# Three edits to a two-step graph kernel: when a mean is taken, what the first product waits for, and how search passes are spread

## The chip, the cores and the metric

One core of one Trainium2 chip. The metric is the device time in microseconds, from the first to the last instruction of one launch, as a median of runs. The engines are PE (TensorE), DVE (VectorE), ACT (ScalarE), POOL (GpSimd) and SP (SyncE, which here only issues DMAs). A time such as 1236.90 is a place in the profiled execution, in us from its start.

## The reference, cut to what matters

```
h = relu(layernorm(x))                       # x: 4096 x 256
S = adj + eye;  Rf = S / rowsum;  Rb = S / colsum[:, None]
Xf, Xb, Xa = h, h, h;  Z = 0
for s in range(2):
    Q = Xa @ W1;  K = Xa @ W3                # W1, W3: 256 x 64
    logits = Q @ W2 @ K.T                    # 4096 x 4096
    A = softmax of logits over the entries of the nucleus (top-p, p = 0.9) of each row
    Xf = Rf @ Xf;  Xb = Rb @ Xb;  Xa = A @ Xa
    Z = Z + Xf @ U1[s] + Xb @ U2[s] + Xa @ U3[s]
out = x + layernorm(h + Z) * gamma + beta
```

All is float32. The nucleus of a row is found without a sort: a threshold on the exponentials is searched for, and the entries above it are kept.

## The kernel before, in words

Rows are cut into T = 32 tiles of 128. Everything of a step stays on chip except the adjacency matrix, which is streamed through a ring of four slots (adj_ring) in pieces of 4 x 128 x 128, eight pieces a row tile; SP refills a slot once PE and, in step 0, POOL have used it. Each engine runs one instruction queue in program order, and the order of the work is written out by hand; engines wait for each other on counting semaphores.

A step has these stages. *Projection*: eight groups of four tiles are transposed on PE (transpose_group) and projected (project) to keys and queries; ACT writes the high parts (high_parts), DVE the low parts (group_low, with k_done and q_done). The queries go through DRAM and come back tile by tile. *Mean of the keys*: ACT sums the keys as it writes them, DVE adds these sums (sum_keys), PE multiplies the result with the query weights (mean_weights), DVE copies that row (read_mean_row, L1020 to L1024) and takes, per tile, the mean logit of each row with one product (mean_of). ACT needs a tile's mean in the first of its search passes.

*A row tile in attend*: PE computes logits in two halves (logit_rows, two groups of 1024 columns each), DVE evacuates each half (evacuate) with the row's running extreme; behind the second half it sets negmax. ACT then runs search passes over the 4096 values (search_pass): pass 0 is the exponential with some 15 small operations behind it, odd passes sum the part above a point, even ones count signs and then choose the next point; five passes in step 0, seven in step 1. DVE then brackets the threshold (find_cut), isolates the last candidates and masks (mask); in step 0, between two of its parts, a callback runs that is read_adj(1) for the first tile. PE transposes the masked row (transposes), ACT copies the transposes (to_sbuf) and PE multiplies with the nodes (weighted). Beside it PE adds up adjacency tiles (adj_piece) in PSUM bank sx, which DVE reads (read_adj, sum_adj). Step 0 starts adjacency tiles 0 to 2 ahead of attend; between the halves of logits of tiles 0, 1 and 2 it places one piece of adjacency tile 0 each, and two pieces behind.

*The switch* lies between the steps, for all rows v = 0 to 31: PE transposes row v + 1 (value_rows, 4 transposes), waits for ACT's copy xt of row v (v_xt_ready), and multiplies row v with U1, U2 and U3 of both steps, three products r = 3v + j, alternately into the banks sx and acc (values). A product is held until the bank's reader of two products ago is done. Rows 0 to 15 (V_DVE) are evicted by DVE, two instructions per product (value_rows on DVE), rows 16 to 31 by ACT; POOL sums three parts and SP stores them to base_dram. Rows 0 to 5 have a half of logits of the next step's tiles 0 to 2 behind their products, which DVE evacuates too, and DVE takes two tiles' means a row. In rows 0 to 15 ACT does its one copy a row, and search passes of tiles 0 and 1 of step 1 from PASS_IN_V: two a row in rows 2 to 4 and one in row 5 for tile 0, one a row in rows 6 to 12 for tile 1. DVE searches tile 0's threshold behind row 15, and tile 1's in attend.

PE's queue at the head of the switch, from L929 on, reads:

```
pe.wait_ge(k_done, 2 * NGROUP)
pe.wait_ge(q_done, 2 * NGROUP)
pe.wait_ge(p_xt_ready, 4 * NGROUP)
mean_weights(1)
value_rows(0)
for v in range(T):
    values(v)
    if v < 2 * BUFS:
        logit_rows(1, v // 2, v // 2, 1, v % 2)
```

The mean goes to the bank acc, so values(0) waits for its reader (mean_row_read) before its first product.

Of the kernel before, what the change touches and what calls it, by code (L numbers as in the profile page):

```python
# [17 lines left out]
D = 256  # L18
# [42 lines left out]
PASS_AT = ((0, 2, 3, 4, 5), (0, 1, 2, 3, 4, 5, 6))  # L61
V_OUT = 6
# [31 lines left out]
PASS_IN_V = {v: tuple((0, k) for k in (2 * v - 4, 2 * v - 3) if k < PASSES[1]) for v in range(2, 6)}  # L94
PASS_IN_V.update({6 + k: ((1, k),) for k in range(PASSES[1])})


def build(nc, x, adj_t, W1T, W2, W3, U1, U2, U3, gamma, beta, out):
    ctx = ExitStack()
    with ctx:  # L100
# [109 lines left out]
        sx = ps("sx", [P, BANK])  # L210

# [341 lines left out]
        def _(act):  # L553
# [186 lines left out]
            for v in range(T):  # L740
                if v + 1 < T:
                    value_rows(v + 1)
                if v >= V_DVE:
                    values(v)
                else:
                    for u, k in PASS_IN_V.get(v, ()):
                        search_pass(1, u, u, k)
# [9 lines left out]
        def _(pe):  # L757
# [27 lines left out]
            def mean_weights(s):  # L785

                pe.wait_ge(key_summed, s + 1)
                nc.tensor.matmul(acc[:, 0:D], key_sum[:, :], wq_t, start=True, stop=True).then_inc(mean_full, 1)
# [87 lines left out]
            def values(v):  # L876
# [4 lines left out]
                if v == 0:  # L881
                    pe.wait_ge(mean_row_read, 2)
                for j in range(3):
# [10 lines left out]
                    ins.then_inc(v_full, 1)  # L894

# [14 lines left out]
            for u in range(BUFS):  # L910
                for half in range(2):
# [3 lines left out]
                    adj_piece(0, 0, 2 * u + half)  # L915
            for k in range(2 * BUFS, NPIECE):
                adj_piece(0, 0, k)
# [11 lines left out]
            pe.wait_ge(k_done, 2 * NGROUP)  # L929
            pe.wait_ge(q_done, 2 * NGROUP)  # L930
            pe.wait_ge(p_xt_ready, 4 * NGROUP)
            mean_weights(1)
            value_rows(0)
            for v in range(T):
                values(v)
                if v < 2 * BUFS:
                    logit_rows(1, v // 2, v // 2, 1, v % 2)
# [8 lines left out]
        def _(dve):  # L946
# [73 lines left out]
            def read_mean_row(s):  # L1020

                dve.wait_ge(mean_full, s + 1)
                v.tensor_copy(mean_row[:, :], acc[:, 0:D]).then_inc(mean_row_read, 1)
# [24 lines left out]
            for s in range(2):  # L1048
# [61 lines left out]
                def value_rows(r):  # L1110

                    for j, scale in enumerate((rinv, cinv, None)):
# [5 lines left out]
                        if j == 1:  # L1118
                            dve.wait_ge(mean_ready, T + r + 1)
# [318 lines left out]
                if s:  # L1438
                    for g in range(NGROUP):
                        group_low(1, g)  # L1440
                    sum_keys(1)
                    seq(v.memset(window[:, :, SEG:], 0.0))
                    read_mean_row(1)
                    for u in (0, 1):
                        mean_of(1, u)
                if s == 0:
                    for u in range(BUFS):
# [3 lines left out]
                        evacuate(u, u, 0)  # L1451
                        if u == 0:
                            read_mean_row(0)
                        mean_of(0, u)
                        evacuate(u, u, 1)
                    read_adj(0)
                    choose(0, 0, lambda: read_adj(1))
                    read_adj(2)
# [56 lines left out]
```

## Time and profile before

| | us |
|---|---|
| median of 3 runs | 3006.72 |
| lowest, highest of them | 2989.42, 3007.0 |
| the profiled execution's own time | 2989.35 |
| its span, first to last instruction | 2987.2 |
| PE busy | 2921.8 |
| DVE busy | 2591.3 |
| ACT busy | 2217.6 |

The profile is one execution; its busy times are sums over the span. A row of a view in order of time gives start, length, engine, line, operation, output and input with their shapes, the count of instructions merged in it, and in square brackets the idle time of the engine before it with what ended that. PEld is PE's weight load, which overlaps its matmuls; lengths of matmuls are modelled and hold their fill, so the distance between starts is the better measure. The granted clock is a share of 2.4 GHz; its two levels are 1.2 and 2.4.

### The profile page before, as it was taken

To read this page: it belongs to the slowest core of one execution; us is meant where nothing else is said; L and a number is where in the kernel's file an instruction comes from. 1 tells how busy PE (TensorE), PEld (TensorE's weight loads), DVE (VectorE), ACT (ScalarE), POOL (GpSimd) and SP (SyncE) were. 2 spreads that over 40 slices of the span, in tenths; PEclk is the share of its full clock that TensorE was granted. 3 is DMA by queue.
4 is the path that set the end of the run, shared out by engine and by line. 5 is a ranking of instruction groups with operands and counts; after the bars stand their busy time and mean duration, and the time that the engine had idled before them with its cause. 6 is when DMAs were issued, how large, how long until landed. Compare 5 with 4: busy or idle time off the path is not lost.

```text
span 2987.2 us, 40593 instructions
## 1 busy us (share of the span) xinstructions
PE 2921.8 (98%) x11978; PEld 2067.4 (69%) x11978; DVE 2591.3 (87%) x8090; ACT 2217.6 (74%) x3047; POOL 1046.9 (35%) x1519
## 2 busy tenths in 40 slices
PE   6899999999999998999999999999999999999999
PEld 4788888888888886544466666666666666666666
DVE  7798888888888887466399999999999999999996
ACT  5877888887788885484478787878778787878781
POOL 1754544555545440135113232232323232323223
PEclk9999999999999998999999999999999999999999
DMA  4221211111111110100111111111111111111110
GB/s 143 98 67 62 68 65 67 65 65 65 65 66 64 65 63 15 41 22 23 61 47 61 51 61 50 58 53 57 51 57 55 56 59 49 61 52 59 49 57 33
DMA packets 118024, 173.40 MB, mean 58 GB/s; under 512 B 13425, under 2 KB 52145, under 8 KB 117681
## 3 DMA queue, kind: packets, MB, share of 16 engines
q1 hardware_dynamic: 117248, 169.66, 17.2%
q14 instruction: 249, 2.03, 0.2%
q8 instruction: 95, 1.56, 0.2%
q10 hardware_dynamic: 432, 0.15, 0.0%
HBM read 157.17 MB, written 12.58 MB: 57 GB/s over the span
## 4 chain that ended last, share of the span: by engine, by line
PE 94%; ACT 2%; DVE 2%; issue 1%; DMA 0%; POOL 0%; SPq 0%; DVEq 0%; ACTq 0%; POOLq 0%
PE sx L814 44%; PE acc L837 29%; PE tr L826 7%; PE logits L801 4%; PE logits L800 4%; PE sx L892 2%; PE acc L892 2%; ACT dump L640 1%; PE logits L782 1%; PE tr L770 0%; PE tr L873 0%; ACT probs L618 0%; DVE shared L1262 0%; DVE scratch L1257 0%; DVE parts L970 0%
## 5 line engine op out<-in xcount | busy, mean ns | idle before, releaser
L640 ACT ACTIVATE dump<-probs,minus 128x4096 int8<-128x4096 f32 x320 | 1185.0, 3703 | 1.3 <-ACT minus L654 0.7
L837 PE MATMUL acc<-nodes,xt 128*128 128x256 f32 x4096 | 975.7, 380 | 9.8 <-ACT xt L663 9.4
L837 PEld LDWEIGHTS acc<-nodes,xt 128*128 128x128 f32 x4096 | 772.9, 190 | 210.7 <-issue 103.1
L814 PE MATMUL sx<-big,adj_ring 128*128 128x512 f32 x2048 | 915.2, 592 | 1.1 <-issue 0.8
L663 ACT ACTIVATE xt<-tr 128x512 f32<-128x512 f32 x512 | 300.2, 593 | 529.0 <-PE tr L826 493.7
L814 PEld LDWEIGHTS sx<-big,adj_ring 128*128 128x128 f32 x2048 | 372.1, 190 | 387.6 <-issue 387.1
L814 PE MATMUL sx<-nodes,adj_ring 128*128 128x257 f32 x2048 | 483.1, 381 | 9.5 <-DVE rinv L1067 9.5
L446 POOL TENSOR_TENSOR parts<-adj_ring 128x256 f32<-128x256 f32 x256 | 258.7, 1011 | 522.2 <-DMA adj_ring<-adj_t_dram 479.4
L814 PEld LDWEIGHTS sx<-nodes,adj_ring 128*128 128x128 f32 x2048 | 374.5, 191 | 57.2 <-DVE rinv L1067 10.3
L1056 DVE TENSOR_SCALAR_CACHE_REDUCE probs<-logits 128x1024 f32<-128x1024 f32 x256 | 304.7, 1219 | 76.7 <-PE tr L826 67.4
L1262 DVE MAX8 shared<-scratch 128x8 f32<-128x256 f32 x960 | 319.0, 404 | 0.0
L826 PE MATMUL tr<-ident,probs 128*128 128x128 f32 x2048 | 307.7, 273 | 4.6 <-DVE small L1408 4.6
L826 PEld LDWEIGHTS tr<-ident,probs 128*128 128x128 f32 x2048 | 255.2, 140 | 63.3 <-DVE small L1408 5.0
L1257 DVE SCALAR_TENSOR_TENSOR scratch<-probs,small 128x4096 f32<-128x4096 f32 x64 | 288.0, 4500 | 2.3
L618 ACT ACTIVATE probs<-probs,small 128x4096 f32<-128x4096 f32 x64 | 236.8, 3700 | 13.8 <-DVE small L1060 13.8
L800 PE MATMUL logits<-k_stack,q_tile 128*128 128x512 f32 x512 | 226.9, 443 | 3.8 <-DVE k_stack L1009 2.9
L1297 DVE MATCH_REPLACE8 scratch<-shared,scratch 128x264 f32<-128x264 f32 x512 | 206.5, 417 | 0.0
L801 PE MATMUL logits<-k_stack,q_tile 128*128 128x512 f32 x512 | 202.1, 395 | 0.0
L450 POOL TENSOR_TENSOR parts<-parts 128x128 f32<-128x128 f32 x248 | 178.8, 721 | 19.4
L505 POOL TENSOR_TENSOR small<-bn 128x1 f32<-128x1 f32 x31 | 5.9, 190 | 512.3 <-DVE bn L1081 512.3
L1387 DVE SCALAR_TENSOR_TENSOR probs<-probs,small 128x4096 f32<-128x4096 f32 x32 | 147.5, 4608 | 0.0
L1216 DVE SCALAR_TENSOR_TENSOR scratch<-probs,bracket 128x4096 f32<-128x4096 f32 x32 | 143.8, 4494 | 1.1
(262 smaller groups left out, 3229.9 us busy)
## 6 DMA issues: line engine op xcount, KB each, us to landing
adj_ring<-adj_t_dram SPq DMA_DIRECT2D x512, 256.0 KB, 2.7
q_tile<-q_dram SPq DMA_DIRECT2D x128, 64.0 KB, 2.4
nodes<-x_in_dram SPq DMA_DIRECT2D x8, 512.0 KB, 8.4
q_dram<-probs SPq DMA_DIRECT2D x32, 128.0 KB, 2.4
base_dram<-parts SPq DMA_DIRECT2D x32, 128.0 KB, 1.7
parts<-base_dram SPq DMA_DIRECT2D x32, 128.0 KB, 2.1
x_in<-x_in_dram SPq DMA_DIRECT2D x31, 128.0 KB, 2.0
out_dram<-x_in SPq DMA_DIRECT2D x31, 128.0 KB, 2.9
```

What stands on the lines that cost most here:

```text
L446: seq(pool.tensor_tensor(out=cols_part[:, :, :], in0=piece[:, :, 0:64], in1=piece[:, :, 64:128], op=ALU.add))
L618: act.activation(probs[:, b, :], probs[:, b, :], ACT.Exp, bias=negmax[:, b:b + 1], scale=-1.0, accum_out=z).then_inc(passes_done, 1)
L640: act.activation(dump[:, :], probs[:, b, :], func, bias=minus[:, e:e + 1], accum_out=into[:, b, e:e + 1]).then_inc(passes_done, 1)
L663: act.activation(xt[:, k % 2, :], tr[:, k % 2, :], ACT.Copy).then_inc(xt_ready, 1)
L800: nc.tensor.matmul(o, q_tile[:, b, 0, :], k_stack[:, cs], start=True, stop=False)
L801: ins = nc.tensor.matmul(o, q_tile[:, b, 1, :], k_stack[:, cs], start=False, stop=True)
L814: ins = nc.tensor.matmul(sx[:, 0:width], adj_ring[:, k % RING, c, :], src[:, ch, 0:width], start=ch == 0, stop=ch == T - 1)
L826: ins = nc.tensor.transpose(tr[:, k % 2, j * P:(j + 1) * P], probs[:, b, (k * TB + j) * P:(k * TB + j + 1) * P], ident[:, :])
L837: ins = nc.tensor.matmul(acc[:, 0:D], xt[:, k % 2, j * P:(j + 1) * P], nodes[:, ch, 0:D], start=ch == 0, stop=ch == T - 1)
L1056: v.tensor_scalar(probs[:, b, k * LW:(k + 1) * LW].rearrange("p (j n) -> p j n", j=2), logits[:, pair, :], -1.0, None, ALU.mult, ALU.min, ...
L1257: q(v.scalar_tensor_tensor(out=window[:, :, 0:SEG], in0=whole, scalar=cut, in1=whole, op0=ALU.is_lt, op1=ALU.mult, accum_out=below))
L1262: v.max(cand[:, 8 * k:8 * k + 8], window[:, k, 0:SEG])
```

## The change

In the start of step 0, PE takes adjacency pieces 0 and 1 behind the first half of logits, one piece behind each of the next four halves, and two behind the last (FIRST_ADJ); DVE evacuates both halves of a tile before it reads the mean row and takes the tile's mean. In the switch, mean_weights(1) moves from ahead of the transposes to behind the first product with U, with the waits on the low parts, and writes a logits bank (mean_at[1]) in place of acc; the wait for its reader moves ahead of the first half of logits; DVE reads it and takes the means of tiles 0 and 1 inside value_rows(0), between its first and second product; sum_keys(1) goes ahead of the last group_low. Search passes in the switch run one a row in rows 2 to 15: tile 0's in rows 2 to 8, tile 1's in rows 9 to 15.

```diff
--- before.py
+++ after.py
@@ -59,6 +59,7 @@
 PASSES = tuple(1 + 2 * n for n in POINTS)
 SHARE = (0.95, 0.9)
 PASS_AT = ((0, 2, 3, 4, 5), (0, 1, 2, 3, 4, 5, 6))
+FIRST_ADJ = ((0, 1), (2,), (3,), (4,), (5,), (6, 7))
 V_OUT = 6
 INVERT_AT = 1
 V_DVE = T // 2
@@ -91,8 +92,7 @@
             self.wait()
             self.eng.sem_clear(self.sem)
             self.k = 0
-PASS_IN_V = {v: tuple((0, k) for k in (2 * v - 4, 2 * v - 3) if k < PASSES[1]) for v in range(2, 6)}
-PASS_IN_V.update({6 + k: ((1, k),) for k in range(PASSES[1])})
+PASS_IN_V = {2 + u * PASSES[1] + k: (u, k) for u in range(2) for k in range(PASSES[1])}
 
 
 def build(nc, x, adj_t, W1T, W2, W3, U1, U2, U3, gamma, beta, out):
@@ -208,6 +208,7 @@
         tr = ps("tr", [P, 2, BANK])
         acc = ps("acc", [P, BANK])
         sx = ps("sx", [P, BANK])
+        mean_at = (acc[:, 0:D], logits[:, 2, 0:D])
 
         x_loaded = [sem(f"x_loaded{k}") for k in range(2 * PARTS)]
         w_loaded = sem("w_loaded")
@@ -743,7 +744,8 @@
                 if v >= V_DVE:
                     values(v)
                 else:
-                    for u, k in PASS_IN_V.get(v, ()):
+                    if v in PASS_IN_V:
+                        u, k = PASS_IN_V[v]
                         search_pass(1, u, u, k)
             attend(1)
             inverse_std(T - 2)
@@ -785,7 +787,7 @@
             def mean_weights(s):
 
                 pe.wait_ge(key_summed, s + 1)
-                nc.tensor.matmul(acc[:, 0:D], key_sum[:, :], wq_t, start=True, stop=True).then_inc(mean_full, 1)
+                nc.tensor.matmul(mean_at[s], key_sum[:, :], wq_t, start=True, stop=True).then_inc(mean_full, 1)
 
             def logit_rows(s, t, b, nth, half):
 
@@ -878,8 +880,6 @@
                 if v + 1 < T:
                     value_rows(v + 1)
                 pe.wait_ge(v_xt_ready, v + 1)
-                if v == 0:
-                    pe.wait_ge(mean_row_read, 2)
                 for j in range(3):
                     r = 3 * v + j
                     if r >= 2:
@@ -892,6 +892,10 @@
                         ins = nc.tensor.matmul((sx, acc)[r % 2][:, :], xt[:, v % 2, which * P:(which + 1) * P],
                                                u_all[:, j, c, :], start=c == 0, stop=c == DC - 1)
                     ins.then_inc(v_full, 1)
+                    if r == 0:
+                        pe.wait_ge(k_done, 2 * NGROUP)
+                        pe.wait_ge(q_done, 2 * NGROUP)
+                        mean_weights(1)
 
             pe.wait_ge(w_loaded, 16 * 3)
             for c in range(DC):
@@ -912,9 +916,8 @@
                     logit_rows(0, u, u, 1, half)
                     if u == 0 and half:
                         mean_weights(0)
-                    adj_piece(0, 0, 2 * u + half)
-            for k in range(2 * BUFS, NPIECE):
-                adj_piece(0, 0, k)
+                    for k in FIRST_ADJ[2 * u + half]:
+                        adj_piece(0, 0, k)
             for u in range(1, LEADS[0]):
                 for k in range(NPIECE):
                     adj_piece(0, u, k)
@@ -926,13 +929,12 @@
             transpose_group(1, 0)
             for g in range(NGROUP):
                 project(1, g)
-            pe.wait_ge(k_done, 2 * NGROUP)
-            pe.wait_ge(q_done, 2 * NGROUP)
             pe.wait_ge(p_xt_ready, 4 * NGROUP)
-            mean_weights(1)
             value_rows(0)
             for v in range(T):
                 values(v)
+                if v == 0:
+                    pe.wait_ge(mean_row_read, 2)
                 if v < 2 * BUFS:
                     logit_rows(1, v // 2, v // 2, 1, v % 2)
             pe.wait_ge(v_out, V_OUT * V_DVE)
@@ -1020,7 +1022,7 @@
             def read_mean_row(s):
 
                 dve.wait_ge(mean_full, s + 1)
-                v.tensor_copy(mean_row[:, :], acc[:, 0:D]).then_inc(mean_row_read, 1)
+                v.tensor_copy(mean_row[:, :], mean_at[s]).then_inc(mean_row_read, 1)
                 dve.wait_ge(mean_row_read, s + 1)
 
             def mean_of(s, t):
@@ -1116,6 +1118,10 @@
                         if j == 0 and r >= 2:
                             dve.wait_ge(base_stored[r % 2], 16 * (r // 2))
                         if j == 1:
+                            if r == 0:
+                                read_mean_row(1)
+                                for u in (0, 1):
+                                    mean_of(1, u)
                             dve.wait_ge(mean_ready, T + r + 1)
                         if j < 2:
                             v.tensor_scalar(summed, bank[:, 0:D], scale[:, r:r + 1], None, ALU.mult).then_inc(v_out, 1)
@@ -1437,25 +1443,24 @@
 
                 if s:
                     for g in range(NGROUP):
+                        if g + 1 == NGROUP:
+                            sum_keys(1)
                         group_low(1, g)
-                    sum_keys(1)
                     seq(v.memset(window[:, :, SEG:], 0.0))
-                    read_mean_row(1)
-                    for u in (0, 1):
-                        mean_of(1, u)
                 if s == 0:
                     for u in range(BUFS):
                         if u == 1:
                             dve.wait_ge(q_first, 32)
                             dve.wait_ge(q_stored, 32 * (NGROUP - 1))
                         evacuate(u, u, 0)
+                        evacuate(u, u, 1)
                         if u == 0:
                             read_mean_row(0)
                         mean_of(0, u)
-                        evacuate(u, u, 1)
                     read_adj(0)
                     choose(0, 0, lambda: read_adj(1))
-                    read_adj(2)
+                    for u in range(2, LEADS[0]):
+                        read_adj(u)
                 else:
                     for r in range(V_DVE):
                         value_rows(r)
```

## Rows read from the trace of the kernel before

**Rows 1.** the page's busy times: us, share of the span, instructions

```profile
PE 2921.8 (98%) x11978; PEld 2067.4 (69%) x11978; DVE 2591.3 (87%) x8090; ACT 2217.6 (74%) x3047; POOL 1046.9 (35%) x1519
```

**Rows 2.** in order of time, start of step 0, PE, DVE and ACT

```profile
52.49 0.47 PE L800 MATMUL logits<-k_stack,q_tile 128*128 128x512 f32 x1 [2.95 <-DVE k_stack L1009]
...
53.69 1.23 DVE L1056 TENSOR_SCALAR_CACHE_REDUCE probs<-logits 128x1024 f32<-128x1024 f32 x1 [0.87 <-PE logits L801]
...
57.60 0.58 PE L800 MATMUL logits<-k_stack,q_tile 128*128 128x512 f32 x1
...
60.45 0.42 DVE L1023 COPY x_in<-acc 128x256 f32<-128x256 f32 x1 [3.94 <-PE acc L788]
...
61.83 1.22 DVE L1056 TENSOR_SCALAR_CACHE_REDUCE probs<-logits 128x1024 f32<-128x1024 f32 x1
...
64.42 3.72 ACT L618 ACTIVATE probs<-probs,small 128x4096 f32<-128x4096 f32 x1 [12.25 <-DVE small L1060]
...
65.28 1.90 PE L814 MATMUL sx<-nodes,adj_ring 128*128 128x257 f32 x8
```

**Rows 3.** in order of time, end of the start, DVE and PE

```profile
89.01 0.15 DVE L1133 TENSOR_SCALAR small<-sums 128x1 f32<-128x1 f32 x1 [7.08 <-ACT dump L640]
...
105.06 15.75 PE L814 MATMUL sx<-nodes,adj_ring 128*128 128x257 f32 x64 [8.90 <-DVE rinv L1067]
```

**Rows 4.** in order of time, head of the switch, ACT and PE

```profile
1234.21 0.59 ACT L570 ACTIVATE probs<-logits 64x512 fp32r<-64x512 f32 x1
...
1236.90 0.67 PE L788 MATMUL acc<-gam,key_sum 64*128 64x256 f32 x2 [3.43 <-DVE key_sum L1018]
...
1238.19 0.60 ACT L685 ACTIVATE xt<-tr 128x512 f32<-128x512 f32 x1 [3.39 <-PE tr L873]
```

**Rows 5.** chain of waits, head of the switch: start us, us, what

```profile
1238.95 3.18 PE sx L892 x4
...
1242.13 1.72 PE acc L892 x4
...
1247.42 0.44 PE tr L873 x4
```

**Rows 6.** windows: us, busy of five engines (instructions), PEclk, DMA share, GB/s

```profile
1238.85:1242.00 3.15, 3.15 (x6) 1.39 (x6) 0.06 (x2) 0.60 (x1) 0.00 (x0) 0.58 0.16 46
...
1289.70:1293.00 3.30, 3.29 (x5) 1.51 (x6) 0.00 (x0) 3.30 (x1) 0.00 (x0) 0.54 0.00 0
```

**Rows 7.** in order of time, PE's transposes of the switch, one per row

```profile
1247.26 0.60 PE L873 MATMUL tr<-ident,big 128*128 128x128 f32 x4
...
1254.70 0.60 PE L873 MATMUL tr<-ident,big 128*128 128x128 f32 x4
...
1296.43 0.60 PE L873 MATMUL tr<-ident,big 128*128 128x128 f32 x4
...
1302.02 0.60 PE L873 MATMUL tr<-ident,big 128*128 128x128 f32 x4
```

**Rows 8.** in order of time, PE's first products of rows 5 and 6

```profile
1279.50 1.98 PE L892 MATMUL acc<-u_all,xt 128*128 128x512 f32 x4 [1.91 <-ACT xt L685]
...
1289.70 3.46 PE L892 MATMUL sx<-u_all,xt 128*128 128x512 f32 x4 [2.52 <-ACT xt L685]
```

**Rows 9.** in order of time, ACT's passes 0 to 3 of tile 0

```profile
1257.44 3.71 ACT L618 ACTIVATE probs<-probs,small 128x4096 f32<-128x4096 f32 x1 [1.51 <-DVE small L1060]
...
1264.68 3.71 ACT L640 ACTIVATE dump<-probs,minus 128x4096 int8<-128x4096 f32 x1 [0.17 <-ACT guess L635]
...
1268.87 3.70 ACT L640 ACTIVATE dump<-probs,minus 128x4096 int8<-128x4096 f32 x1
...
1275.16 3.71 ACT L640 ACTIVATE dump<-probs,minus 128x4096 int8<-128x4096 f32 x1 [0.17 <-ACT minus L654]
```

**Rows 10.** in order of time, DVE's first work of attend in step 1

```profile
1465.66 0.48 DVE L1073 SCALAR_TENSOR_TENSOR parts<-sx,rinv,parts 128x256 f32<-128x256 f32 x1 [72.76 <-PE sx L814]
```

**Rows 11.** PE's waits from 1466 us to the end: total, times, longest

```profile
PE sx L814 <- DVE parts L1075: 0.3, 1, 0.3
```

## The prediction, made before the result

> **What bounds the kernel now.** First the page's busy times: PE is busy for 98% of the span [rows 1]. A PE that is never idle can't be helped by moving work around, so the question is where its missing 65 us lie, and which of them this change touches. It touches two stretches: the start of step 0 (about 52 to 121 us) and the switch between the steps (1231 to 1345 us), in which the products with U run. I read the time-ordered view of both, then the chain of waits for the switch, the windows with the granted clock, and last PE's waits behind the switch.
>
> At the start, DVE evacuates the first half of row tile 0, then stands idle for 3.94 us until the mean row comes out of PE, copies it, takes the mean of tile 0, and only then evacuates the second half (61.83); the exponential of tile 0 starts at 64.42 [rows 2]. That half's logits begin on PE only at 57.60, behind one adjacency piece. The exponential heads a chain: five passes on ACT, DVE waits 7.08 us for the last of them at 89.01, DVE's search, and inside it read_adj(1), for which PE waits 8.90 us before adjacency tile 2 [rows 3]. Behind that tile PE runs without a pause. So the start ends when ACT's chain ends, and a microsecond at the head of that chain is one at the end of the start.
>
> In the switch PE has three pauses. It idles 3.43 us for the mean of the keys, which sits ahead of everything else in PE's queue [rows 4], and the first product behind it takes 3.18 where the next takes 1.72 [rows 5], at a granted clock of 0.58, so for most of it at the 1.2 GHz level of the two [rows 6]. Later it waits 1.91 and 2.52 us for ACT's copy xt of rows 5 and 6, and behind the second of these the product runs slow again (3.46 as the trace shows it, clock 0.54) [rows 6, 8]. Both copies stand behind two search passes on ACT: a copy is issued once a row, and between copies ACT has up to two passes.
>
> Behind the switch PE waits 0.3 us in total over 1500 us [rows 11], and DVE's first work there follows 72.76 us of idleness [rows 10]. Whatever PE gains in the switch arrives at the end in full.
>
> **The change, part by part.**
>
> *Start.* Removed from between DVE's two halves: the idle 3.94, the copy (0.42) and the mean. Added ahead of the second half's logits on PE: adjacency piece 1, 1.8 us (a piece shows 1.90 with its fill, row 65.28). So these logits start at 57.60 + 1.8 = 59.4. The first eviction of a half follows its logits by 53.69 - 52.49 = 1.20, so at 60.6; from that eviction to the exponential it is 64.42 - 61.83 = 2.59, which gives 63.2 in place of 64.42: **1.2 us** [rows 2]. The mean is now taken behind the evacuation; ACT needs it only after the 3.7 us exponential, while the copy and the mean are over 1.5 us after the half, so they are hidden; without that cover they would cost what they cost now, about 1.4. What is late next: DVE's wait for the last pass moves with ACT. Adjacency tile 0 ends near 57.6 + 7 x 1.8 + 5 x 1.85 + 0.67 = 80 (pieces; halves of logits, 7.44 - 5.59 of [rows 7]; the mean), long before ACT's chain. Ring pieces 0 and 1 are both on chip, so the second costs no DMA wait; SP refills the ring slots in the same order, one of them sooner. Bounds: if piece 1 runs at the low level it takes 3.6 and the exponential starts at 65.0, a loss of 0.6; at the full level 1.2 is the most. I take 1.2, since the trace has the logits at 57.60 and what follows at full speed.
>
> *Mean of the keys in the switch.* PE no longer waits for DVE's low parts: the transposes of rows 0 and 1 follow the last projection at once, and the first product waits only for ACT's copy. ACT finishes its last high part at 1234.21 + 0.59 = 1234.80; the copy takes 0.60 and PE follows at about 1235.5, against 1238.95 in the chain: 3.45 earlier. The mean (0.67) now stands between the first and the second product and adds 0.67. If the first product runs in 1.72, not 3.18, that is 1.46 more. Sum 3.45 - 0.67 + 1.46 = **4.2 us** [rows 4, 5]. The waits behind the first product: the low parts and the key sum end near 1236.4, the product near 1237.2, so this wait is empty by 0.8 us. Queued behind it are product 2 and all of PE; if the low parts were later, PE would lose as much. On DVE the read of the mean row and the two means (0.42 + 2 x 0.42, at most 2 x 0.99 by the start's) now lie between the first and second eviction. They fit: they begin near 1238.2 and end by 1240, where product 2's result comes at 1239.6, and its bank is asked for again only by the first product of row 1, near 1243.5. POOL and the base_dram stores on SP follow these evictions by as much; gamma's load waits for the mean matmul, and nothing near waits for it. Before the logits, PE waits for the read of the mean row, done near 1238.7; the logits come at 1241.3.
>
> The price of the clock is the open part. After 1.91 us of idleness (1279.50) the product shows 1.98; after 2.52 us it shows 3.46 [rows 8]. The new pause is about 1.1 us, between transposes and first product, so by these rows it stays at the full level. The Trainium skill (TensorE: Matmul & The Clock Gate, "What's actually happening") says that the check behind this clock isn't tied to the kernel, so that the same kernel has a varying number of slow matmuls. By that rule a short pause might be punished too, and the sum of this part would be 2.8 in place of 4.2. Bounds of this part: 2.7 to 4.3.
>
> *One pass a row.* The work is the same, 14 passes; rows 2 to 8 hold tile 0's, rows 9 to 15 tile 1's. A row with a half of logits takes 7.44 us on PE, one without 5.59 [rows 7]. On ACT pass 0 takes 7.24 with its small operations, pass 1 about 3.7, pass 2 6.29, a copy 0.5 to 0.6 [rows 9]. In rows with logits 6.29 + 0.5 is under 7.44: nothing piles up. In rows without, passes 0, 2 and 4 of tile 1 run over: lateness of the next copy 0.5 + 7.24 - 5.59 = 2.15, then 0.75, 1.95, 0.55, 1.75, 0.35, 0. A copy may be late by 4.8 us (possible 0.6 after its row starts, 0.6 long, needed 5.59 + 0.44 after, the 0.44 being the next transposes [rows 5]). So no copy holds PE. From the transposes at 1247.26 to those at 1296.43 PE takes 49.17; without waits five rows of 7.44 and one of 5.59 make 42.79: **6.4 us**, the slow product included [rows 7, 8]. Bounds: 4.3 (one of the two pauses stays with nothing else) to 6.4. Tile 0's last pass ends near row 8, tile 1's with row 15, some 4 us later than now relative to nothing: DVE asks for tile 0's only behind row 15, and for tile 1's after its idle 72.76 us [rows 10]. ACT's first eviction is for row 16, and its last pass ends half a microsecond before that row starts.
>
> *Key sums ahead of the last low part; read_adj in a loop:* nothing; the same operations, hidden behind ACT's last high part.
>
> Sum 1.2 + 4.2 + 6.4 = 11.8 us. Against the profiled execution's own time of 2989.35 that is **2977.6**. The runs shown give 2989.42, 3006.72 and 3007.0; the profiled one is with the lowest, and the median lies 17.4 above it. Nothing in the profile says which of the two a run takes, so I carry the saving to the median: 3006.72 - 11.8 = **2994.9**, and the range has to hold both.
>
> **The rivals.**
>
> A, *part of the gain doesn't come*: the start gives nothing since ACT's head isn't what piece 1 leaves room for, and the first product stays slow: 11.8 - 1.2 - 1.4 = 9.2, so 2997.5 (2980.2 on the profile's level). For it: PE idled 2.95 us just ahead of this stretch too (52.49), so its clock may be low there [rows 2]. Against it: the logits at 57.60.
>
> B, *the passes do not fit and the saving moves to rows 9 to 15*, on the other side. Place: the copies behind passes 0, 2 and 4 of tile 1. Each late copy that repeats the pause of 1289.70 costs 2.52 + 3.18 - 1.72, about 4.0 [rows 5, 8]; three of them 12, a little above the whole 11.8: 3006.9, slower by nothing that can be measured, and more if others follow. It decides only if a pass is over 2.6 us (4.8 - 2.15) longer than now. Against it: ACT's passes keep to 3.70 wherever they run [rows 9].
>
> C, *the change does nothing at the end*, as something else is late behind the switch and absorbs it: 3006.7. For it only that such chains are common; against it PE's 0.3 us of waiting and DVE's 72.76 of idleness [rows 10, 11].
>
> **How the numbers follow.** My forecast 0.72, A 0.17, B 0.04, C 0.07. Forecast and A lie at 2977 to 2981 or, on the median's level, 2994 to 2998; parts' bounds sum to 6.4 and 11.9, so 2977.5 to 2983 and 2994.8 to 3000.3. The range is 2974 to 3001, and what is left out is B, C and the corners. A measurement of this kernel can't tell less than about 1% from no change. The forecast is 0.4%; over 1% only if the level changes as well between the two kernels (3006.7 to under 2976.7): 0.07. Slower by over 1% needs B several times over: 0.02.
>
> **What would show it.** Right: the exponential of tile 0 near 63.2 and tile 2's adjacency 1.2 sooner; the first product with U near 1235.5 less 1.2, with 1.72 to the mean; no PE wait on xt in rows 1 to 15; rows 16 on 11.8 earlier. Wrong: a new wait of PE on the low parts, on the mean row or on the copies of rows 10 to 15, a slow product behind the 1.1 us pause, or a wait after 1466 that wasn't there.

## The result, and the profile after

| | before | after |
|---|---|---|
| median of 11 runs | 2989.42 | 2978.63 |
| lowest, highest | 2987.7, 3007.0 | 2975.79, 2995.02 |
| the profiled execution's own time | 2989.35 | 2995.02 |
| its span | 2987.2 | 2993.0 |
| DVE busy | 2591.3 | 2611.5 |

The ratio is 0.996 with a 95% interval of 0.9941 to 0.9979: faster by 0.4%, small but clear of the spread. The times of both kernels fall on two levels, before near 2989 and 3001 to 3007, after near 2977.5 and 2993 to 2995, with one run of 2985.59 between them. No disturbed core or lower mean clock goes with the upper one, and it turns out to lie in how two engines of this kernel meet. The profiled execution after is on the upper level, that of before on the lower. So the two traces differ in two things, and each has to be read in its own stretch.

**The start**, in order of time, after (compare [rows 2, 3]):

```profile
52.24 0.47 PE L802 MATMUL logits<-k_stack,q_tile 128*128 128x512 f32 x1 [2.95 <-DVE k_stack L1011]
...
59.04 0.58 PE L802 MATMUL logits<-k_stack,q_tile 128*128 128x512 f32 x1
...
60.35 1.23 DVE L1058 TENSOR_SCALAR_CACHE_REDUCE probs<-logits 128x1024 f32<-128x1024 f32 x1 [3.43 <-PE logits L803]
...
62.95 3.71 ACT L619 ACTIVATE probs<-probs,small 128x4096 f32<-128x4096 f32 x1 [11.02 <-DVE small L1062]
...
103.62 4.64 PE L816 MATMUL sx<-nodes,adj_ring 128*128 128x257 f32 x12 [9.03 <-DVE rinv L1069]
```

The second half's logits come 6.80 us behind the first logits, not 5.11, because of the second piece. DVE waits 3.43 for them instead of 3.94 for the mean row. From first logits to exponential it is 10.71 in place of 64.42 - 52.49 = 11.93: 1.2 us. In both traces part of this stretch runs at the 1.2 GHz level (granted clock 0.50): before from 53.77 to 57.04, over the last three logits and piece 0, after from 52.6 to 56.03, over nearly all of the first eight logits.

**The switch**, in order of time, after (compare [rows 4 to 8]):

```profile
1230.20 1.93 PE L784 MATMUL logits<-dump,parts 128*128 128x512 f32 x4
...
1234.14 1.98 PE L892 MATMUL sx<-u_all,xt 128*128 128x512 f32 x4 [1.14 <-ACT xt L686]
...
1236.05 0.70 PE L790 MATMUL logits<-gam,key_sum 64*128 64x256 f32 x2
1236.68 1.98 PE L892 MATMUL acc<-u_all,xt 128*128 128x512 f32 x4
...
1242.07 0.60 PE L875 MATMUL tr<-ident,big 128*128 128x128 f32 x4
...
1284.83 0.60 PE L875 MATMUL tr<-ident,big 128*128 128x128 f32 x4
```

The one pause left is 1.14 us, ahead of the first product, which runs at the full level. From the last projection to the transposes behind row 0 it is 1242.07 - 1230.20 = 11.87; before it was 1247.26 - 1231.54 = 15.72, so 3.85 us less. From there to row 7's transposes it is 42.76 in place of 49.17: 6.41 us. No product waits for xt in between. At row 7 the changed kernel is 11.6 us ahead.

**Attend of step 1** is where the profiled execution loses it all again. PE's waits there, after (total, times, longest; before [rows 11]):

```profile
PE sx L816 <- DVE parts L1077: 9.7, 21, 0.6
PE tr L828 <- DVE small L1414: 1.0, 2, 0.5
```

and DVE's first large product of tiles 5 and 30, after:

```profile
1652.18 4.49 DVE L1222 SCALAR_TENSOR_TENSOR scratch<-probs,bracket 128x4096 f32<-128x4096 f32 x1
...
2882.68 4.49 DVE L1222 SCALAR_TENSOR_TENSOR scratch<-probs,bracket 128x4096 f32<-128x4096 f32 x1
```

The same two, before:

```profile
1663.78 4.49 DVE L1216 SCALAR_TENSOR_TENSOR scratch<-probs,bracket 128x4096 f32<-128x4096 f32 x1
...
2877.40 4.48 DVE L1216 SCALAR_TENSOR_TENSOR scratch<-probs,bracket 128x4096 f32<-128x4096 f32 x1
```

A tile takes 1230.50 / 25 = 49.22 us after and 1213.62 / 25 = 48.54 before. Over 25 tiles that is 16.9 us, about the distance between the levels (2995.02 less some 2977.5), and the chain that ended last is DVE's for 39% of the span, where before it had 2% (the page's chain, after):

```profile
PE 52%; DVE 39%; issue 7%; ACT 2%; DVEq 0%; POOL 0%; DMA 0%; ACTq 0%; POOLq 0%
```

and before:

```profile
PE 94%; ACT 2%; DVE 2%; issue 1%; DMA 0%; POOL 0%; SPq 0%; DVEq 0%; ACTq 0%; POOLq 0%
```

What differs inside a tile is POOL's place. POOL finishes an earlier tile's rows (write_rows), once ACT has delivered the reciprocal root (inverse_std). Before, in order of time, DVE and POOL:

```profile
2008.44 0.16 DVE L1218 TENSOR_TENSOR bracket<-bracket,small 128x1 f32<-128x1 f32 x1
...
2010.74 0.20 DVE L1191 SCALAR_TENSOR_TENSOR small<-bracket 128x1 f32<-128x1 f32 x1
...
2011.22 0.16 DVE L1194 TENSOR_TENSOR small<-small,bracket 128x1 f32<-128x1 f32 x1
2011.42 4.48 DVE L1257 SCALAR_TENSOR_TENSOR scratch<-probs,small 128x4096 f32<-128x4096 f32 x1
...
2011.71 4.79 POOL L524 TENSOR_TENSOR parts<-parts,gam 128x256 f32<-128x256 f32 x1
```

and after (L1197, L1200 and L1263 are L1191, L1194 and L1257 of before; POOL's L525 is L524):

```profile
2000.10 1.07 POOL L430 TENSOR_TENSOR pads<-ident 128x1 f32<-128x1 f32 x1 [6.75 <-ACT small L679]
...
2001.16 0.17 DVE L1224 TENSOR_TENSOR bracket<-bracket,small 128x1 f32<-128x1 f32 x1
...
2002.43 0.38 DVE L1177 TENSOR_TENSOR small<-small 128x1 f32<-128x1 f32 x1
...
2003.58 0.73 POOL L525 TENSOR_TENSOR parts<-parts,gam 128x256 f32<-128x256 f32 x1
...
2003.71 0.61 DVE L1197 SCALAR_TENSOR_TENSOR small<-bracket 128x1 f32<-128x1 f32 x1
...
2004.61 0.52 DVE L1200 TENSOR_TENSOR small<-small,bracket 128x1 f32<-128x1 f32 x1
2005.17 4.48 DVE L1263 SCALAR_TENSOR_TENSOR scratch<-probs,small 128x4096 f32<-128x4096 f32 x1
```

Before, POOL comes a little late, its multiplication is shut out by DVE's second large product (4.79 us for work of 0.73) and DVE loses little: one operation behind that product, L1260, takes 0.43 in place of the 0.15 of after. After, POOL starts some 1.7 us earlier against DVE, within the last microsecond of the first large product, and does nearly all its work between the two. There it hits DVE's one-column operations with two inputs: 0.61 for 0.20, 0.52 for 0.16, 0.38 for 0.15 (the last, L1177, is L1171 of before). The stretch from L1218 to L1257, 2.98 us before, takes 4.01 after (L1224 to L1263). DVE was nearly the bound already: of a tile's 48.54 us before it was busy for 46.6, and the 1.96 us left are still there after (49.22 less 47.27 of busy time), so they are not room that it could give up. With most of a microsecond more DVE sets the pace. PE, ACT and with them POOL then follow DVE, so the meeting repeats in every tile: in 25 tiles in a row after, POOL's multiplication takes 0.72 or 0.73, where before it takes 4.3 to 4.8 in 28 of its 31 tiles.

That gave the question for the experiments: is the upper level this meeting (theory 2), and are the parts of the change worth what the traces say (theory 1)?

### The profile page after: what moved, and what is told of

Read it like the earlier page. It is cut to its first block, busy times and chain, and to the rows that moved or that the text cites. A ratio compares the mean times of both kernels' runs of the same rounds, so it can differ in the third digit from the quotient of the medians.

```text
span 2993.0 us, 40591 instructions
## 1 busy us (share of the span) xinstructions
PE 2923.3 (98%) x11978; PEld 2066.5 (69%) x11978; DVE 2611.5 (87%) x8090; ACT 2221.8 (74%) x3047; POOL 971.1 (32%) x1519
## 4 chain that ended last, share of the span: by engine, by line
PE 52%; DVE 39%; issue 7%; ACT 2%; DVEq 0%; POOL 0%; DMA 0%; ACTq 0%; POOLq 0%
PE sx L816 19%; PE acc L839 17%; DVE scratch L1303 6%; DVE shared L1268 4%; DVE scratch L1263 4%; PE tr L828 4%; DVE scratch L1222 4%; DVE probs L1058 3%; PE sx L892 3%; PE acc L892 3%; PE logits L803 2%; PE logits L802 2%; DVE shared L1277 2%; DVE shared L1275 2%; ACT dump L641 1%
## 5 line engine op out<-in xcount | busy, mean ns | idle before, releaser
L1263 DVE SCALAR_TENSOR_TENSOR scratch<-probs,small 128x4096 f32<-128x4096 f32 x64 | 288.8, 4512 | 2.3
```

The costliest lines, as they stand in the source:

```text
L1263: q(v.scalar_tensor_tensor(out=window[:, :, 0:SEG], in0=whole, scalar=cut, in1=whole, op0=ALU.is_lt, op1=ALU.mult, accum_out=below))
```

## The experiments

### The start alone

```diff
-                    adj_piece(0, 0, 2 * u + half)
-            for k in range(2 * BUFS, NPIECE):
-                adj_piece(0, 0, k)
+                    for k in FIRST_ADJ[2 * u + half]:
+                        adj_piece(0, 0, k)
 ...
                         evacuate(u, u, 0)
+                        evacuate(u, u, 1)
                         if u == 0:
                             read_mean_row(0)
                         mean_of(0, u)
-                        evacuate(u, u, 1)
```

> The kernel before with the edit to the start of step 0 alone: two adjacency pieces behind the first half of logits, and both halves evacuated ahead of the mean. Theory 1 (the exponential of tile 0 heads the start's chain): it starts 1.2 to 1.5 us earlier than 64.42, adjacency tile 2 starts as much earlier than 105.06, and everything up to 1230 us lies 1.2 to 1.5 earlier; the switch keeps its waits of 3.43, 1.91 and 2.52. The time is 1.2 to 1.5 lower if step 1 runs as in the profile of before. Rival (the chain is held by something else): adjacency tile 2 stays at 105. Theory 2, on the time as a whole: an execution in which POOL's multiplication with gamma runs in 0.73 us between DVE's two large products of step 1, not behind the second in 4.3 to 4.8, has tiles of 49.2 us in place of 48.5 and is some 17 us longer; this can meet this kernel as well as any other.

2988.5 us against 2989.15 before, ratio 1.0004 (0.9983 to 1.0024). The exponential didn't move; in order of time, PE and ACT:

```profile
52.26 0.77 PE L801 MATMUL logits<-k_stack,q_tile 128*128 128x512 f32 x1 [2.95 <-DVE k_stack L1009]
...
60.30 0.59 PE L801 MATMUL logits<-k_stack,q_tile 128*128 128x512 f32 x1
...
64.23 3.72 ACT L619 ACTIVATE probs<-probs,small 128x4096 f32<-128x4096 f32 x1 [12.28 <-DVE small L1060]
```

A miss. First logits to second half took 8.04 us, to the exponential 11.97, as before. From 52.26 to 58.12 the granted clock was 0.50, so that the logits and most of piece 0 ran at the lower level, behind the pause of 2.95, which PE has here in every variant that leaves it. What an execution shows of this edit hangs on how long that low stretch is: in four traces with two pieces the exponential comes 10.71, 11.97, 12.03 and 9.15 us behind the first logits, in four with the start of before 11.93, 11.79, 11.61 and 10.22. The means are 10.97 and 11.39, but the clock differs from trace to trace. Two pairs have it nearly alike. At the full level throughout it is 9.15 (e_inv0) against 10.22 (e_mean), and with a low stretch that covers nearly all of the first eight logits and little of the pieces 10.71 (after) against 11.79 (e_pass, the run below with the passes alone). Either way the edit is worth 1.1 us. In e_start the low stretch was 5.9 us long, not 3.3 as in the profile of before, and took that back.

### The mean of the keys alone

```diff
-            pe.wait_ge(k_done, 2 * NGROUP)
-            pe.wait_ge(q_done, 2 * NGROUP)
             pe.wait_ge(p_xt_ready, 4 * NGROUP)
-            mean_weights(1)
             value_rows(0)
 ...
+                    if r == 0:
+                        pe.wait_ge(k_done, 2 * NGROUP)
+                        pe.wait_ge(q_done, 2 * NGROUP)
+                        mean_weights(1)
```

with DVE's part of it, and the start and the passes as before.

> The kernel before with the mean of the keys in the switch moved alone (and the key sums ahead of the last low part); the start and two passes a row as before. Theory: the first product with U starts 3.5 us earlier than before on the switch's own clock and runs at the full level behind a pause of 1.1 us, so that the transposes of row 2 come 4.2 to 4.5 us earlier counted from the last projection; the waits for xt in rows 5 and 6 (1.91, 2.52) stay, since ACT's passes move with DVE's evictions. Whole switch 4.2 to 4.5 shorter. Rival (the mean's new wait takes the place of the old one, or the first product stays slow): 2.8 or less.

2984.6 us, ratio 0.9986 (0.997 to 1.0003). From the last projection to the transposes behind row 0 it is 11.85 in place of 15.72: 3.87 us, under the 4.2 to 4.5 that were expected. The waits of rows 5 and 6 stayed (1.92 and 2.50), but the product behind the second one was not slow, where in the profile of before it was; in order of time, PE:

```profile
1273.97 1.98 PE L891 MATMUL acc<-u_all,xt 128*128 128x512 f32 x4 [1.92 <-ACT xt L686]
1284.18 1.98 PE L891 MATMUL sx<-u_all,xt 128*128 128x512 f32 x4 [2.50 <-ACT xt L686]
1296.13 1.98 PE L891 MATMUL sx<-u_all,xt 128*128 128x512 f32 x4 [0.51 <-ACT xt L686]
```

Part of what the faster product saved came back as a wait of 0.51 at a later row that the profile of before doesn't have. That ACT's passes set the pace there too is likely; no run tested it.

### One pass a row alone

```diff
-PASS_IN_V = {v: tuple((0, k) for k in (2 * v - 4, 2 * v - 3) if k < PASSES[1]) for v in range(2, 6)}
-PASS_IN_V.update({6 + k: ((1, k),) for k in range(PASSES[1])})
+PASS_IN_V = {2 + u * PASSES[1] + k: (u, k) for u in range(2) for k in range(PASSES[1])}
```

> The kernel before with one search pass a row in rows 2 to 15 alone. Theory: PE's waits for xt in rows 5 and 6 are gone, no new one comes in rows 7 to 15, and from the transposes behind row 0's logits to those of row 7's successor it is 42.8 us in place of 49.17; 6.4 us. The 3.43 wait at the head stays. Rival (passes run over in the rows without logits): a new wait of 2 us or more in rows 10 to 15.

2982.69 us, ratio 0.9974 (0.9953 to 0.9995). From behind row 0 to row 7 it is 42.74 us in place of 49.17, and PE waits for nothing from 1240 to 1346. Theory 1 holds for this part, which is the largest; no pause came back in rows 10 to 15. The start of this run, which is that of the kernel before, is the partner of the pair above and of the next run; in order of time, PE and ACT:

```profile
52.15 0.64 PE L800 MATMUL logits<-k_stack,q_tile 128*128 128x512 f32 x1 [2.95 <-DVE k_stack L1009]
...
63.94 3.72 ACT L617 ACTIVATE probs<-probs,small 128x4096 f32<-128x4096 f32 x1 [12.11 <-DVE small L1060]
```

### One piece ahead of the second half

```diff
-FIRST_ADJ = ((0, 1), (2,), (3,), (4,), (5,), (6, 7))
+FIRST_ADJ = ((0,), (1,), (2,), (3,), (4,), (5, 6, 7))
```

in the changed kernel.

> The changed kernel with one adjacency piece behind the first half of logits, as before, and three behind the last; DVE's order stays changed. Theory: piece 1 ahead of the second half of logits costs the 1.6 to 1.8 us that it takes; without it the exponential of tile 0 starts at 61.2 to 61.6 in place of 62.95, adjacency tile 2 at 101.9 to 102.3 in place of 103.62, and the kernel is 1.5 us faster than the changed one up to the switch. Rival (the second piece fills a pause that PE has anyway, or DVE is not free): the exponential stays within 0.3 of 62.95.

2975.82 us, 0.9951 (0.9934 to 0.9968). In order of time, PE and ACT:

```profile
52.69 0.66 PE L802 MATMUL logits<-k_stack,q_tile 128*128 128x512 f32 x1 [2.95 <-DVE k_stack L1011]
57.73 0.59 PE L802 MATMUL logits<-k_stack,q_tile 128*128 128x512 f32 x1
...
61.65 3.71 ACT L619 ACTIVATE probs<-probs,small 128x4096 f32<-128x4096 f32 x1 [9.27 <-DVE small L1062]
```

8.96 us from first logits to exponential. The first eight logits ran low and nearly all of the piece at the full level, as in the run with the passes alone. So DVE's new order alone is worth 11.79 - 8.96 = 2.8 us, and the second piece gives back 1.75 of it (10.71). Nothing in these traces needed the piece there. All eight runs are on the lower level (2975.75 to 2976.93), though POOL's work is where it was in the changed kernel; in the profiled one its multiplication takes 4.3 to 5.0 in all but the last three tiles, nearly as in the trace before.

### POOL's work later in the tile, in both kernels

ACT delivers the reciprocal root, for which POOL waits, behind batch INVERT_AT of a tile's transposes, counted from 0.

```diff
-INVERT_AT = 1
+INVERT_AT = 2
```

in the changed kernel:

> The changed kernel with ACT's reciprocal root (inverse_std, for which POOL's last stage of a finished tile waits) behind the third batch of a tile in step 1 instead of the second, so that this POOL work starts some 6 us later within a tile. Theory 2 (the upper level of the times is this POOL work between DVE's two large products, where it slows DVE's small operations by about a microsecond a tile and makes DVE the bound): POOL now meets DVE in its second large product or in the maxima behind it, never between the two; every tile takes 48.5 us, PE waits for DVE under 1 us in attend of step 1, and all executions lie within 4 us of 2977, none near 2993. Rival (the level comes from DMA or from the clock, and POOL's place is an effect of it): about four executions in ten are 15 us or more above the lowest, as in the changed kernel.

and in the kernel before:

> The same move of ACT's reciprocal root in the kernel before. Theory 2: all executions near 2989, none near 3001 to 3007; against the previous run's kernel it is 11 to 12 us slower, which is the effect of the change alone, without the levels. Rival: three executions in ten stay some 12 to 17 us above the lowest.

2977.67 us (2975.93 to 2978.59, 8 runs) and 2988.33 us (2986.13 to 2990.03, 12 runs). No run of either is on an upper level, while the kernel before, timed beside them, had 7 of 25 above 3000, and the changed kernel 5 of 11 above 2985. With the 18 runs of the three variants further below that have the same edit it is none of 38. The count alone would not settle it, since the run with one piece had none of 8 without this edit; the trace says more. POOL's work now lies behind the second large product; in order of time, DVE and POOL of the changed kernel with the edit:

```profile
1999.04 0.16 DVE L1197 SCALAR_TENSOR_TENSOR small<-bracket 128x1 f32<-128x1 f32 x1
...
1999.48 0.16 DVE L1200 TENSOR_TENSOR small<-small,bracket 128x1 f32<-128x1 f32 x1
1999.68 4.49 DVE L1263 SCALAR_TENSOR_TENSOR scratch<-probs,small 128x4096 f32<-128x4096 f32 x1
...
2004.41 4.99 DVE L1268 MAX8 shared<-scratch 128x8 f32<-128x256 f32 x15
...
2006.64 0.72 POOL L525 TENSOR_TENSOR parts<-parts,gam 128x256 f32<-128x256 f32 x1
```

Neither engine is slowed: POOL's multiplication takes 0.72 or 0.73 in every tile, and the 15 maxima take 4.99 here and 4.98 before. PE doesn't wait once behind 1466 us. The levels gone, the change as a whole is 2988.33 - 2977.67 = 10.7 us.

### POOL's work earlier in the tile

```diff
-INVERT_AT = 1
+INVERT_AT = 0
```

in the changed kernel.

> The changed kernel with ACT's reciprocal root behind the first batch of a tile in step 1, so that the POOL work starts some 6 us earlier within a tile, into DVE's small operations ahead of its first large product and, held by it, into those behind it. Theory 2: DVE's small operations are slowed in every tile, tiles take 48.8 to 49.5 us, and every execution is at 2985 or more. Rival (POOL's place does not matter): executions on both levels, 2976 to 2979 among them.

2988.7 us (2986.89 to 2992.01, 10 runs): every one above 2985, none on the lower level, 11 us over the median of the edit to 2. A tile takes 49.00 us in the profiled execution. This is a third time, 4 to 6 us under the changed kernel's upper level, and another meeting: POOL now runs into the start of DVE's first large product. Two tiles, in order of time, POOL and DVE:

```profile
1797.99 4.67 DVE L1222 SCALAR_TENSOR_TENSOR scratch<-probs,bracket 128x4096 f32<-128x4096 f32 x1
1798.46 4.79 POOL L526 TENSOR_TENSOR x_in<-x_in,parts 128x256 f32<-128x256 f32 x1
...
2336.13 5.02 DVE L1222 SCALAR_TENSOR_TENSOR scratch<-probs,bracket 128x4096 f32<-128x4096 f32 x1
2336.15 0.73 POOL L526 TENSOR_TENSOR x_in<-x_in,parts 128x256 f32<-128x256 f32 x1
```

Where POOL's addition starts 0.3 to 0.5 us behind DVE's product, it is held up (4.79 for 0.73) and the product takes 4.52 to 4.68. Where the two starts lie within 0.03 us of each other, POOL is through in 0.73 and the product takes 5.03 in place of 4.49. One value moved by one batch takes the upper level away; moved the other way it brings a loss in every run. With that I take theory 2 as shown for the changed kernel. The upper level of the kernel before was never profiled: that it is the same meeting rests on its absence in 12 runs with the edit to 2.

### The best of both

> The changed kernel with one adjacency piece behind the first half of logits (as in e_one) and the reciprocal root behind the third batch (as in e_inv2). Theory: from the first logits of tile 0 to its exponential some 9.0 us (11.9 before, 10.7 to 12.0 with two pieces), every tile of step 1 at 48.5, all executions within 4 us of each other, median 2975 to 2976. Rival (the placement of pieces and POOL's place act on each other): executions above 2985.

(the edits of one piece and of the third batch together.) 2974.94 us, 0.9946 (0.9925 to 0.9967), six runs within 1.9 us, at the lower edge of what was expected. In the profiled execution the clock stayed up behind the 2.95 pause, so that first logits to exponential took 7.40 instead of 9.0. Beside the 9.15 and 10.22 above, also at the full level, that gives the second piece 1.75 and DVE's order 2.8 us again.

Next, no piece between the two halves, with the third batch kept (INVERT_AT = 2):

```diff
-FIRST_ADJ = ((0, 1), (2,), (3,), (4,), (5,), (6, 7))
+FIRST_ADJ = ((), (0, 1), (2,), (3,), (4,), (5, 6, 7))
```

> As e_best, but with no adjacency piece between the two halves of tile 0's logits (two behind the second). Theory (what lies ahead of the second half on PE is paid in full, more where the clock is at its low level): from the first logits to the exponential 6.8 to 7.5 us, adjacency tile 2 1.5 to 2.2 sooner than in e_best, median 2973.5 to 2974.5. Rival (PE then waits for DVE's evictions and the piece is only moved behind): 8.5 or more.

2974.98 us, 0.9946 (0.9925 to 0.9966). 7.56 us to the exponential, just over the expected 6.8 to 7.5, with the first seven products at the low level. Adjacency tile 2 began at 100.17, only 0.29 sooner than the 100.46 of the run before, where 1.5 to 2.2 were expected, and the median is above the expected 2973.5 to 2974.5: a miss on all three. The two traces differ in their clock. Against 8.96, with one piece and nearly the same logits low, the piece between the halves costs 1.4. The time is that of one piece within the runs' spread.

Then piece 0 ahead of the first logits and piece 1 behind the second half (FIRST_ADJ = ((), (1,), (2,), (3,), (4,), (5, 6, 7)), again with the third batch):

```diff
+            adj_piece(0, 0, 0)
             pe.wait_ge(k_done, NGROUP)
             pe.wait_ge(q_done, NGROUP)
-            pe.wait_ge(h_ready, PARTS * GROUP)
-            pe.wait_ge(h_half, PARTS * GROUP)
```

(those two waits now stand ahead of the piece.)

> As e_none, but adjacency piece 0 runs ahead of the first logits, in the 2.95 us for which PE waits there for DVE's low parts. Theory (the slow products behind that wait come from the wait): with PE's pause cut to about 1.1 us no product behind it runs at the low level, the first logits are not later, and their start to the exponential is 6.5 to 6.9 us; median some 0.3 to 1 us under e_none's. Rival (the clock falls there whatever PE does): products of 0.43 us spacing remain among the first logits.

2973.74 us (2973.16 to 2974.31), 0.9942 (0.9921 to 0.9963), the lowest median of all and 1.2 under the run before, a little more than expected. In order of time, PE with no piece between the halves:

```profile
52.09 0.77 PE L802 MATMUL logits<-k_stack,q_tile 128*128 128x512 f32 x1 [2.95 <-DVE k_stack L1011]
...
53.51 0.63 PE L803 MATMUL logits<-k_stack,q_tile 128*128 128x512 f32 x1
53.93 0.63 PE L802 MATMUL logits<-k_stack,q_tile 128*128 128x512 f32 x1
```

and with piece 0 in the pause:

```profile
49.16 1.90 PE L816 MATMUL sx<-nodes,adj_ring 128*128 128x257 f32 x8
52.28 0.47 PE L802 MATMUL logits<-k_stack,q_tile 128*128 128x512 f32 x1 [1.21 <-DVE k_stack L1012]
...
53.51 0.40 PE L803 MATMUL logits<-k_stack,q_tile 128*128 128x512 f32 x1
53.75 0.39 PE L802 MATMUL logits<-k_stack,q_tile 128*128 128x512 f32 x1
```

0.42 us between products in the first, 0.23 to 0.24 in the second, and 6.39 us from first logits to exponential, under the expected 6.5. The 1.8 us of work cost nothing, since the first logits still wait for DVE, and the six runs lie within 1.2 us. The clock stayed up in this execution, but that the shorter pause did it is not shown: of the eleven traces with the pause of 2.95, three (e_mean, e_inv0, e_best) stayed at the full level too. With nothing between the halves PE now waits 0.49 us for DVE's first eviction (at 54.86), so its evictions now bound most of this stretch.

## Why the prediction was right or wrong

- **The sum against the profiled time, 11.8 us:** nearly right. The trace has 1.22 + 3.85 + 6.41 = 11.5 by row 7, the two kernels without levels 10.7.
- **Carrying the saving to the median, 3006.72 - 11.8 = 2994.9:** wrong, and the largest error. The median of 11 runs before is 2989.42, and after 2978.63, 16.3 us from the forecast and 1 us from the 2977.6 that the sum gave on the profile's own level. The range of 2974 to 3001 held it because it was drawn around both levels. Three runs were too few to say which level is the common one. "Nothing in the profile says which of the two a run takes" was wrong as well, though it took a trace of the other level to see it: POOL's multiplication takes 4.8 us on the lower level and, in the one trace of the upper, 0.73.
- **"Whatever PE gains in the switch arrives at the end in full":** it holds on one level only. PE's 0.3 us of waiting over 1500 us said that PE was the bound, not by how much. DVE's spare time per tile was under what one meeting with POOL costs. Rival C, something late behind the switch that absorbs the gain, was given 0.07; in the profiled execution after, this is what happened, with the waits of PE behind 1466 us at 10.7 in place of 0.3, one of the forecast's own signs of being wrong.
- **The start, 1.2 us:** the size was right, 1.2 in the profiled execution and 1.1 in the two pairs of traces with like clocks. The step "what follows at full speed" was not: in the trace before, the clock was already low from 53.77 to 57.04, ahead of the logits at 57.60, and piece 0 took 2.56 (55.04 to 57.60) in place of 1.8. With the edit alone, and in one more trace of the two pieces, this low stretch was 5.9 us long, and the gain was gone (11.97 and 12.03). What ran low there was piece 0, not piece 1 as in the bounds, and the loss was 0.1 at most, not 0.6. The pause of 2.95 just ahead is what rival A did name. The forecast also took the piece for part of the price of the gain; without it the gain is 2.8.
- **The mean, 4.2 us:** 3.85. The place of the first product was within 0.1 (3.37 earlier against 1238.85, its start in the view in order of time, forecast 3.45 against the chain's 1238.95); most of the rest is that the first product takes 1.91 from start to start even at the full level (granted clock 1.00) and the one behind the mean 1.82, not 1.72 each. The wait on the low parts was empty and DVE's reads were hidden, as the steps had it.
- **The clock:** the 1.14 us pause stayed at the full level in all eight traces that have it. The reasoning for that was not sound, though: the step took 1.91 us of idleness as safe and 2.52 as not, and in the kernel before with the third batch a pause of 1.91 was followed by a slow product (below), with the mean alone one of 2.50 by a fast one. The rule that was weighed against the rows, in the Trainium skill (TensorE: Matmul & The Clock Gate, "What's actually happening"), says just this, that the number of slow matmuls varies between runs of one kernel; the traces agree, and its sum of 2.8 did not come about.
- **One pass a row, 6.4 us:** right, 6.41 and 6.43 in two traces. No product waited for a copy in rows 9 to 15, so their lateness stayed under the room of 4.8, and rival B did not occur.

The waits of rows 5 and 6 in the kernel before with the third batch, in order of time, PE:

```profile
1280.12 3.67 PE L892 MATMUL acc<-u_all,xt 128*128 128x512 f32 x4 [1.91 <-ACT xt L685]
1290.32 1.98 PE L892 MATMUL sx<-u_all,xt 128*128 128x512 f32 x4 [0.80 <-ACT xt L685]
```

The slow product of row 5 left 0.80 of the wait of row 6, which is 2.52 before: nearly all that the slow product cost would have been a wait for ACT anyway.

## What to carry to other kernels

Where a kernel's runs fall on two levels, compare how long the same instruction of a neighbouring engine takes in a trace of each: here POOL's multiplication started 0.9 us earlier against DVE's product, and one constant settled it in 38 runs. Before taking one execution's start as the measure of an edit, compare the clock: only traces with like clocks gave the edit's own size. Of work put ahead of the head of a chain, ask whether it can go into the pause before it instead; there it cost nothing here. A bound engine with a second one busy for 96% of its period is close to two bounds: what the first gains, the second may take.

## What the runs showed of the hardware that was not expected

DVE and POOL held each other up where both instructions read two inputs from SBUF. POOL's 256-column multiplication takes 0.73 us alone and 4.1 to 5.0 when DVE's product of 4096 columns has begun; in the tile shown DVE's one-column operations take 0.38 to 0.61 in place of 0.15 to 0.20 beside POOL's, and DVE's large product takes 5.03 in place of 4.49 where POOL's operation starts at the same time and is not held up. The 15 maxima (MAX8, one input) lose nothing. The Trainium skill (GPSIMD Engine Reference, "Specifications") names contention of GpSimd with VectorE instructions of two SBUF inputs, and the traces agree. The Trainium skill (SBUF — State Buffer, "Terms") calls it a lock that is held for the full length of an instruction; the traces agree here too, as the slowed operation of 0.61 ends at 2004.32 and POOL's multiplication at 2004.31. Why one execution of a kernel falls into the one pattern and the next into the other was not found. In every trace with the second batch POOL's first three tiles are alike (4.3 us), and the fourth is the first that differs; no run varied the phase of the engines there by itself.
